# The second block's recurrence in chunks of four steps

### What does this kernel compute?

```python
# 16 sequences, T = 128
xi, z = split(layernorm(x) @ Win.T)
lam = exp(-8 * softplus(omega) * sigmoid(xi @ Wl.T + bl))
v = xi @ Wv.T + bv
h = xi[:, 0]
for t in range(1, T):
    vh = sum(v[t] * h);  vv = sum(v[t] * v[t])
    h = lam[t] * (h - 2 * v[t] * vh / vv) + (1 - lam[t]) * xi[t]
x = x + (silu(z) * h_all) @ Wout.T
```

### What does the change do?

The columns of xi, z, lambda, v and w are ordered by position in a chunk of four steps (position, group, chunk, sequence of the group). Ahead of the recurrence, VectorE makes the products of lambda inside a chunk and the states that a chunk reaches from a zero entering state; GpSimd makes products whose sums are the dots between positions of one chunk, and a small triangular solve on VectorE turns v into vectors u, so that the four scalars s of a chunk are u.h plus a known part, with h the state that enters the chunk. The reciprocal of v.v is taken of four columns a group (tokens on partitions) and spread by matmuls with the identity.

The recurrence then goes over 32 chunks: u*h, the two halves added on VectorE, one matmul with ones, the products of the scalars with the carried w, and a reduction of six terms to the next entering state. Entering states stay in PSUM. ScalarE copies the scalars to SBUF, and GpSimd turns them into drives in five pieces while the chunks go on. After the last chunk, VectorE makes all states again, position after position, in four groups; two groups are gated on GpSimd and two on VectorE. The states come with the opposite sign, and ScalarE negates Wout1.

```diff
+C4 = 4
+NC = T // C4
+KG = GB * NC
+PAIRS = ((1, 0), (2, 1), (3, 2), (2, 0), (3, 1), (3, 0))
+DRIVES = (0, 8, 16, 24, 30, 32)
...
-        vb = LN[:]
-        vw = R[:, 1:3, :, :].rearrange("p h s n -> p h (s n)")
-        rvv = R[:, 3, :, :].rearrange("p s n -> p (s n)")
-        at = lambda buf, t: buf.rearrange("p h (b t) -> p h b t", b=B)[:, :, :, t]
-        slot = lambda first, t: ps[:, first + t % 4, t // 4 * B:(t // 4 + 1) * B]
-        sq = LN
+        wc = xi
+        parts = lambda buf: buf.rearrange("p h (i g k) -> p h i g k", i=C4, g=NG)
+        pos = lambda buf, g: parts(buf)[:, :, :, g, :]
+        row = lambda buf, g: buf.rearrange("p (i g k) -> p i g k", i=C4, g=NG)[:, :, g, :]
+        mix = lambda ap: ap.rearrange("p (i k) -> p i k", i=C4)
+        sq = LN[:, 0, :].rearrange("p (j h i k) -> p j h i k", j=2, h=HI, i=C4)
+        s_sb = LN[:, 0, :]
+        carry = LN[:, 1, 0:HI * B * NC].rearrange("p (h k) -> p h k", h=HI)
+        prod = LN[:, 1, HI * B * NC:].rearrange("p (j w h k) -> p j w h k", j=2, w=2, h=HI)
+        kp = ew0[:].rearrange("p s w n -> p (s w n)").rearrange("p (h j k) -> p h j k", h=HI, k=KG)
+        r0 = R[:, 0, :, :].rearrange("p s n -> p (s n)")
+        ep = r0[:, 0:HI * 3 * KG].rearrange("p (h i k) -> p h i k", h=HI, i=3)
+        gl12 = r0[:, 768:768 + 4 * HI * KG].rearrange("p (j i h k) -> p j i h k", j=2, i=2, h=HI)
+        gl3 = R[:, 3, 0, :].rearrange("p (h k) -> p h k", h=HI)
+        cp = R[:, 1, :, :].rearrange("p s n -> p (s n)")
+        seq = R[:, 2, :, :].rearrange("p s n -> p (s n)")
+        u_tmp = seq[:, 0:768].rearrange("p (h j k) -> p h j k", h=HI, k=KG)
+        c_tmp = seq[:, 768:1024].rearrange("p (j k) -> p j k", k=KG)
+        uh = seq[:, 1024:1280].rearrange("p (s h n) -> p s h n", s=2, h=HI)
+        us = seq[:, 1280:1408].rearrange("p (s n) -> p s n", s=2)
+        ws = seq[:, 1408:1792].rearrange("p (s h b w) -> p s h b w", s=2, h=HI, w=C4 + 2)
+        h_all = ps[:, 6:8, :].rearrange("p a n -> p (a n)").rearrange("p (c h b) -> p c h b", c=NC, h=HI)
+        chunk = lambda buf, c: parts(buf)[:, :, :, :, GB * c:GB * c + GB]
+        ends = lambda buf, c: buf.rearrange("p h (g k) -> p h g k", g=NG)[:, :, :, GB * c:GB * c + GB]
+        in_time = lambda buf, g, h: buf[:, h, gcols(g)].rearrange("p (b c i) -> p i c b", b=GB, i=C4)
+        by_chunk = lambda g, h: (row(buf[:, h], g).rearrange("p i (c b) -> p i c b", b=GB) for buf in (vv, z1))
+        slot = lambda c: ps[:, c % 4, c // 4 * B * C4:(c // 4 + 1) * B * C4]
...
-            tok = lambda buf, g: buf[:, :, gcols(g)].rearrange("p h (b t) -> p h b t", b=GB)
-            for g in range(NG):
-                for buf, src, ready in ((vb, nb, "vv_mm"), (vw, ww, "w_done")):
-                    pool.wait_ge(S[ready], g + 1)
-                    if buf is vb:
-                        pool.wait_ge(S["nb_done"], g + 1)
-                    gp.memset(tok(buf, g)[:, 0, :, 0:1], 0.0)
-                    gp.tensor_tensor(tok(buf, g)[:, :, :, 1:T], tok(vv, g)[:, :, :, 1:T], tok(src, g)[:, :, :, 0:T - 1],
-                                     ALU.mult).then_inc(S["dots_in"], 1)
-                    pool.wait_ge(S["dots_in"], 2 * g + (1 if buf is vb else 2))
-                    gp.tensor_tensor(tok(buf, g)[:, 0, :, 1:T], tok(buf, g)[:, 0, :, 1:T], tok(buf, g)[:, 1, :, 1:T], ALU.add)\
-                        .then_inc(S["dots_sum"], 1)
-            def add_drive(t):
-                pool.wait_ge(S["r_lm"], t)
-                gp.tensor_tensor(grec[:, t % 2], lm[:, (t - 1) % 2, 0], at(nb, t), ALU.subtract).then_inc(S["r_g"], 1)
-            for t in range(1, T):
-                add_drive(t)
+            pool.wait_ge(S["xz_ev"], 4 * NG)
+            gp.memset(cp[:, 0:GT], 0.0)
+            for g in range(NG):
+                L, V, W, C = (pos(buf, g) for buf in (lam, vv, ww, wc))
+                pool.wait_ge(S["gl_done"], 3 * (g + 1))
+                if g:
+                    pool.wait_ge(S["ed_mm"], g)
+                gp.tensor_tensor(ep[:, :, 0], V[:, :, 1], pos(nb, g)[:, :, 0], ALU.mult)
+                for i in (1, 2):
+                    ins = gp.tensor_tensor(ep[:, :, i], V[:, :, i + 1], gl12[:, g % 2, i - 1], ALU.mult)
+                ins.then_inc(S["e_in"], 1)
+                pool.wait_ge(S["w_done"], g + 1)
+                if g:
+                    pool.wait_ge(S["kd_mm"], g)
+                gp.tensor_tensor(kp[:, :, 0:3], V[:, :, 1:4], W[:, :, 0:3], ALU.mult).then_inc(S["k_in"], 1)
+                step(gp.tensor_tensor(C[:, :, 0:3], L[:, :, 1:4], W[:, :, 0:3], ALU.mult))
+                gp.tensor_tensor(kp[:, :, 3:5], V[:, :, 2:4], C[:, :, 0:2], ALU.mult).then_inc(S["k_in"], 1)
+                pool.wait_ge(S["k_in"], 3 * g + 2)
+                step(gp.tensor_tensor(C[:, :, 0:2], L[:, :, 2:4], C[:, :, 0:2], ALU.mult))
+                gp.tensor_tensor(kp[:, :, 5], V[:, :, 3], C[:, :, 0], ALU.mult).then_inc(S["k_in"], 1)
+                pool.wait_ge(S["k_in"], 3 * g + 3)
+                gp.tensor_tensor(C[:, :, 0], L[:, :, 3], C[:, :, 0], ALU.mult).then_inc(S["wc_done"], 1)
+                pool.wait_ge(S["e_in"], g + 1)
+                pool.wait_ge(S["pl_done"], g + 1)
+                gp.tensor_tensor(V[:, :, 1], V[:, :, 1], L[:, :, 0], ALU.mult)
+                gp.tensor_tensor(V[:, :, 2], V[:, :, 2], prod[:, g % 2, 0], ALU.mult)
+                gp.tensor_tensor(V[:, :, 3], V[:, :, 3], prod[:, g % 2, 1], ALU.mult).then_inc(S["vp_done"], 1)
+            for k in range(len(DRIVES) - 1):
+                pool.wait_ge(S["s_copied"], DRIVES[k + 1])
+                cols = slice(GB * DRIVES[k], GB * DRIVES[k + 1])
+                width = cols.stop - cols.start
+                d, n = (buf.rearrange("p h (q k) -> p h q k", k=KG)[:, :, :, cols] for buf in (ww, nb))
+                sk = s_sb.rearrange("p (q k) -> p q k", k=KG)[:, :, cols]
+                step(gp.tensor_tensor(d, d, sk.unsqueeze(1).broadcast_to([P, HI, C4 * NG, width]), ALU.mult))
+                gp.tensor_tensor(d, d, n, ALU.add).then_inc(S["drive1"], 1)
+            pool.wait_ge(S["z_silu"], HI)
+            for g in range(HI):
+                pool.wait_ge(S["h_done"], g + 1)
+                for h in range(HI):
+                    gp.tensor_tensor(in_time(nb, g, h), *by_chunk(g, h), ALU.mult).then_inc(S["g1_pool"], 1)
...
+            def carry_last(g):
+                act.wait_ge(S["w_done"], g + 1)
+                sc.copy(pos(wc, g)[:, :, 3], pos(ww, g)[:, :, 3]).then_inc(S["w3_done"], 1)
+            def e_copy(g):
+                act.wait_ge(S["ed_mm"], g + 1)
+                sc.copy(row(cp, g)[:, 1:4], mix(bank(6)[:, 0, :])[:, 0:3]).then_inc(S["e_ev"], 1)
...
+            def last_local(c):
+                if c >= 2:
+                    act.wait_ge(S["r_h"], c - 1)
+                sc.copy(ws[:, c % 2, :, :, C4 + 1].rearrange("p h (g b) -> p h g b", b=GB), ends(gl3, c)).then_inc(S["g3_in"], 1)
+            act.wait_ge(S["gl_done"], 3 * NG)
+            act.wait_ge(S["vt_mm"], NG)
+            last_local(0)
+            for c in range(NC):
+                if c + 1 < NC - 1:
+                    last_local(c + 1)
+                act.wait_ge(S["s_mm"], c + 1)
+                if c < NC - 1:
+                    act.wait_ge(S["r_w"], 2 * c + 2)
+                sc.copy(s_sb.rearrange("p (q k) -> p q k", k=KG)[:, :, GB * c:GB * c + GB],
+                        slot(c).rearrange("p (q b) -> p q b", b=GB)).then_inc(S["s_copied"], 1)
+            for m in range(HI):
+                sc.mul(w["Wout1"][:, m, :], w["Wout1"][:, m, :], -1.0).then_inc(S["wo_neg"], 1)
...
-            def shift_v(g):
-                dve.wait_ge(S["dots_in"], 2 * (g + 1))
-                v.tensor_tensor(tok(vv, g)[:, :, :, 0:T - 1], tok(vv, g)[:, :, :, 1:T], tok(lam, g)[:, :, :, 0:T - 1],
-                                ALU.mult).then_inc(S["vl_done"], 1)
-            for g in range(NG):
+            def chunk_products(g):
+                L = pos(lam, g)
+                if g >= 2:
+                    dve.wait_ge(S["vp_done"], g - 1)
+                step(v.tensor_tensor(prod[:, g % 2, 0], L[:, :, 0], L[:, :, 1], ALU.mult))
+                step(v.tensor_tensor(prod[:, g % 2, 1], prod[:, g % 2, 0], L[:, :, 2], ALU.mult))
+                v.tensor_tensor(carry[:, :, g * KG:(g + 1) * KG], prod[:, g % 2, 1], L[:, :, 3], ALU.mult).then_inc(S["pl_done"], 1)
+            def states_within_chunk(g):
+                L, N = pos(lam, g), pos(nb, g)
+                if g >= 2:
+                    dve.wait_ge(S["e_in"], g - 1)
+                to = (gl12[:, g % 2, 0], gl12[:, g % 2, 1], gl3[:, :, g * KG:(g + 1) * KG])
+                for i in range(1, C4):
+                    before = N[:, :, 0] if i == 1 else to[i - 2]
+                    step(v.tensor_tensor(to[i - 1], L[:, :, i], before, ALU.mult))
+                    v.tensor_tensor(to[i - 1], to[i - 1], N[:, :, i], ALU.add).then_inc(S["gl_done"], 1)
```

(237 more changed lines are left out.)

11 lines of the change are left out of this document (7 added, 4 removed).

### What does the profiler show before the change?

One profiled execution on the slowest core, in us unless ns is written; L12 is line 12 of the kernel. 1 busy time (PEld: TensorE's weight loads), 2 busy tenths in 40 slices (PEclk: granted clock), 3 DMA queues, 4 the chain that ended last, 5 costly groups with the idle time before them and its releaser, 6 DMA issues.

```text
span 1143.3 us, 15921 instructions
## 1 busy us (share of the span) xinstructions
PE 986.6 (86%) x5754; PEld 734.3 (64%) x5754; DVE 864.4 (76%) x1840; ACT 534.4 (47%) x904; POOL 409.1 (36%) x448
## 2 busy tenths in 40 slices
PE   6666767677979999989779999889986899999998
PEld 4222323232768888876338888857665779999997
DVE  6689999998666555572868888868996478788886
ACT  6664646464543222236800000055663657767774
POOL 6188989898210010121742222253441001001110
PEclk9978989899979999998975555679999899999999
DMA  6000000000000010200000000000000000000001
GB/s 170 0 0 0 1 1 1 0 0 1 1 1 15 15 28 16 64 1 1 0 0 1 1 1 1 1 1 2 2 2 1 1 1 19 20 19 19 20 19 38
DMA packets 19865, 13.87 MB, mean 12 GB/s; under 512 B 3067, under 2 KB 18313, under 8 KB 19786
## 3 DMA queue, kind: packets, MB, share of 16 engines
q1 hardware_dynamic: 19786, 12.84, 4.0%
HBM read 11.79 MB, written 1.05 MB: 11 GB/s over the span
## 4 chain that ended last, share of the span: by engine, by line
PE 52%; DVE 16%; ACT 4%; issue 2%; POOL 1%; DVEq 0%; ACTq 0%
PE ps L1067 18%; PE ps L1061 16%; PE ps L1268 6%; DVE small L945 2%; PE ps L1230 2%; PE ps L1370 2%; DVE lm L902 2%; DVE G L948 1%; DVE rrec L908 1%; PE ps L1312 1%; DVE G L912 1%; PE ps L1261 1%; DVE sdot L906 1%; DVE stats L656 1%; PE ps L1302 1%
## 5 line engine op out<-in xcount | busy, mean ns | idle before, releaser
L1067 PE MATMUL ps<-xhl,whl 128*128 128x512 f32 x960 | 251.0, 412 | 13.0 <-DVE xhl L673 6.7
L1067 PEld LDWEIGHTS ps<-xhl,whl 128*128 128x128 f32 x960 | 182.0, 196 | 53.1 <-issue 12.1
L1268 PE MATMUL ps<-lm,ones 128*128 128x16 f32 x504 | 127.0, 376 | 11.6 <-DVE lm L902 8.2
L1268 PEld LDWEIGHTS ps<-lm,ones 128*128 128x128 f32 x504 | 115.4, 318 | 24.6 <-DVE lm L902 18.8
L1061 PEld LDWEIGHTS ps<-R,G 128*128 128x128 f32 x1024 | 119.0, 192 | 6.4 <-DVE G L991 4.1
L1061 PE MATMUL ps<-R,G 128*128 128x128 f32 x1024 | 119.7, 275 | 3.1 <-DVE G L991 3.1
L628 ACT ACTIVATE G<-ps,w_exp_bi 128x512 f32<-128x512 f32 x128 | 90.0, 703 | 65.9 <-PE ps L1067 54.9
L424 ACT ACTIVATE LN<-X,stats,rstd 128x128 f32<-128x128 f32 x48 | 21.1, 488 | 207.8 <-POOL stats L271 207.6
L307 POOL TENSOR_TENSOR R<-G,R 128x1024 f32<-128x1024 f32 x43 | 104.6, 2449 | 25.3 <-ACT R L478 25.1
L1103 PE MATMUL ps<-bc,sel 96*128 96x512 bf16 x128 | 48.9, 412 | 71.7 <-DVE R L780 26.6
L763 DVE TENSOR_TENSOR_SCAN R<-ps,R 128x1024 f32<-128x1024 f32 x43 | 97.5, 2278 | 9.6 <-POOL R L316 4.8
(11 more groups left out here) (228 smaller groups left out, 1782.6 us busy)
## 6 DMA issues: line engine op xcount, KB each, us to landing
ew<-in_w_dram SPq DMA_DIRECT2D x24, 128.0 KB, 2.2
R<-in_exp_wi_dram SPq DMA_DIRECT2D x8, 256.0 KB, 2.8
R<-in_exp_wo_dram SPq DMA_DIRECT2D x8, 256.0 KB, 3.2
X<-in_x_dram SPq DMA_DIRECT2D x4, 256.0 KB, 4.3
out_dram<-X SPq DMA_DIRECT2D x4, 256.0 KB, 2.3
w_ctxT<-in_ctxT_dram SPq DMA_DIRECT2D x1, 487.5 KB
ew<-in_sw_dram SPq DMA_DIRECT2D x3, 128.0 KB, 2.2
w_W_in<-in_W_in_dram SPq DMA_DIRECT2D x1, 256.0 KB, 4.6
```

The costliest lines, as they stand in the source:

```text
L1067: ins = mm(out, whl[:, wslot(n), i, m * P:(m + 1) * P], xhl[:, j, gcols(g)], start=k == 0, stop=k == 2)
L1268: ins = mm(slot(0, t), ones[:], lm[:, t % 2, 1, h, :], start=False, stop=h == HI - 1, skip_group_check=True)
```

### How long did it take before?

| | |
|---|---|
| time, median of 3 runs | 1146.97 us (1144.1 to 1147.93) |
| profiled execution, own time / span | 1145.01 / 1143.3 us |
| busy in the span: PE, DVE, ACT, POOL | 986.6, 864.4, 534.4, 409.1 us |
| the recurrence in the trace | from 583 to 731 us |
| first step's preparation, DVE | from 536.90 us |
| granted clock of TensorE: 520 to 583, 583 to 731, 731 to 760 us | 0.91, 0.54, 0.75 |

### What did the forecast say?

The serial recurrence was taken to own the span while it runs, mostly fixed cost of small operations. 1147 - 94 (recurrence) + 14 (preparation) + 13 (behind it) + 1 (permuted copies) = 1081 us, between 1062 and 1105.

### What happened to the run time?

Change in run time: +0.51%.

The changed kernel takes 1151.05 us (median of 7 runs, 1149.89 to 1152.76) where the kernel before takes 1144.56 us beside it: a ratio of 1.0051, 95% interval 1.0037 to 1.0065. It is slower by half a per cent. The profiled execution took 1150.28 us, with a span of 1148.5 us.

What follows compares the result with a forecast made beforehand.

Steps and rivals of the forecast that it cites:

- The preparation, forecast to grow by 14 us: Stage before the recurrence: GpSimd 11 to 14 us a group, VectorE about 12, against a rhythm of 11; grows about 14 us.
- the sum: Whole kernel: 1147 - 94 + 14 + 13 + 1 (permuted copies) = 1081 us.
- the remote slower case: Strided PSUM operands and GpSimd's drives stretch links to 3.5 us, preparation +60, replay 25: 1196 us; slower had chance 0.02.
- The recurrence was to save 94 us: Serial stage of 148.0 us: 32 links instead of 127 steps, 54 us for the stage, saving 94 us.
- A link of 1.7 us: One chunk of the recurrence: 0.32 + 0.22 + 0.35 + 0.32 + 0.35 us, and 0.15 us between them.
- the turn through TensorE: In each link of the recurrence: one 64-column matmul with its wait, 0.35 us.
- The 0.20 us wait of a step before: In the old recurrence, each step of four dependent VectorE operations waits about 0.20 us for two small matmuls.
- Behind the recurrence, 13 us: After the recurrence: 12 us of rebuilding behind 3 us of GpSimd's last drives, less 2 us returned by gating.
- The 32 operations that rebuild the states: After the recurrence: 32 serial operations of 256 elements, 0.36 us each, 12 us.
- The gating that VectorE was spared: After the recurrence: two groups gated on GpSimd during the rebuilding return 2 us.
- The slower side: Whole kernel slower than before: chance 0.02, against 0.97 for faster by over 0.3% and 0.01 for within 0.3%.
- The strongest contrary case: Links of 3.5 us (112 us) from strided PSUM operands and GpSimd's drives, preparation +60, replay 25: 1196 us; slower 0.02.

### Why was the prediction wrong?

The forecast was 1081 us, 1062 to 1105, and the kernel takes 1151.05. It had the recurrence, where the time was to be saved, right in direction and three quarters right in size, and missed what it costs to get there. Between the two kernels the recurrence gave 73.0 us; the preparation took back 58.9 and what stands behind the recurrence 19.1.

- **The preparation, forecast to grow by 14 us, grew by 58.9.** This is the step that failed, and the main cause of the outcome. It had been costed engine by engine, 11 to 14 us a group for GpSimd and 12 for VectorE, as if the engines worked beside each other and the fuller one set the rhythm. GpSimd's price was right (56.1 us, 14.0 a group). But in the trace the engines take turns: in 104.8 us VectorE is busy for 70.5, TensorE for 63.5 and GpSimd for 56.1. Runs that took parts out one after another show the parts: moving the small reciprocal ahead of a group's local states, with no work removed, brought the stage from 104.8 to 91.5 us and the kernel to 1136.8; leaving GpSimd's products out as well, 74.3 and 1119.7 us; leaving the triangular solve out as well, 62.2 and 1106.5 us. So, taken out in this order, 13.3 us were TensorE's queue standing for a reciprocal (6.39 and 12.37 us ahead of two groups' matmuls that spread it over the partitions) with the next group's matmuls behind it, 17.2 us GpSimd's products, and 12.1 us the solve. In another order the shares would differ: halving GpSimd's products with the reciprocal left in its place gave 10.0 us. TensorE's clock is in them too, granted at 0.75 in the changed kernel's stage and at 0.89 with all three changes. The last 16.3 us no run took out; TensorE is busy for 54 of the 62 us there, and the dots and spreads that the change adds hold 22 us of the chain that ended last.
- **GpSimd disturbs VectorE, which the sum put at nothing.** It priced GpSimd's operations beside a busy VectorE, but VectorE's as if they ran alone, at 12 us a group; only the remote slower case had links stretched by GpSimd. VectorE was busy for 17.6 us a group, and for 12.6 with GpSimd's products out. With GpSimd's products out, VectorE's busy time in the stage fell from 71.0 to 50.2 us for the same operations: local-state operations took 0.43 us alone and up to 1.92 us beside GpSimd. The Trainium skill says it on the page "SBUF — State Buffer", section "Who interferes with whom": a VectorE instruction with both inputs in SBUF contends with a GpSimd instruction that reads SBUF. The traces agree: the operations that were stretched have both inputs in SBUF.
- **The recurrence was to save 94 us and saved 73.** 32 links took 54 us in the forecast and 74.8 in the trace (640.14 to the end of the last add at 714.89). A link of 1.7 us was estimated, and an undisturbed one takes 2.14. The vector operations were right within 0.1 us each; the turn through TensorE was put at 0.35 us and takes 0.78 at the granted clock of 0.50 (0.53 in two links that another run had at 0.90). The 0.20 us wait of a step before was read as the price of a matmul. But in the kernel before a step's matmul worked on a product made a whole step earlier, and 0.20 us was what of it stuck out; a link in the new chain has no such lead. That is 0.43 us x 32 = 13.8 us. The other 7.5 us are adds held by GpSimd's drives: 0.459 us on average, 0.225 in a run with the drives left out, x 32; there the links took 67.2 us.
- **Behind the recurrence, 13 us were forecast and 19.1 came.** That is the 16.5 us to the residual add and a wait of 2.6 us for the last drives, which was forecast as 3. The 32 operations that rebuild the states took 17.9 us (717.53 to 735.46), 0.46 us from one to the next where 0.36 had been estimated, and 3.2 us more beside GpSimd's gating of the first two groups. The gating that VectorE was spared gave back 1.4 us, where 2 had been put.
- **The slower side had been priced.** The strongest contrary case had the preparation grow by 60 us, which is what happened, but tied it to links of 3.5 us and a 25 us rebuilding that did not come, and it had a chance of 2%. With the preparation alone corrected, from +14 to +58.9, the sum would have given 1126 us; the recurrence (20.8 us) and what is behind it (6.1 us) make most of the other 25, less the 2.4 us by which the kernel before was faster than the 1147 that the sum began with.

### What carries over to other kernels?

When a change shortens a serial chain by doing work ahead of it, follow one group of that work through every queue, in order, before adding up engines: an in-order queue that waits for a small result holds everything behind it, and moving one 0.18 us instruction was worth 13.3 us here. A wait seen in a pipelined loop is what sticks out of an operation, not its price; look at which step's data the operation works on before using it in a loop without a lead. Before moving work to GpSimd beside a VectorE chain, look for the chain's operations with both inputs in SBUF: here those were stretched from 0.22 us to as much as 2.03, and those with one input in PSUM were not.

### What did the runs show of the hardware that was not expected?

- A VectorE instruction with two SBUF inputs waited for the whole of a GpSimd instruction that reads SBUF: the add that started at 657.86 us, 0.37 us behind GpSimd's, ended 0.08 us behind it, after 2.03 us. The links' products and reductions, with one SBUF input, never changed (382 to 392 ns and 360 to 363 ns over 31 links). The page "SBUF — State Buffer" of the Trainium skill, section "Who interferes with whom", has the shared port pair as an exclusive lock, kept for the whole instruction; by that rule, the trace agrees.
- The clock shows in a chain of small matmuls. In the run with GpSimd's products and the solve left out, the recurrence began at a granted clock of 0.90, the 2.4 GHz level for nearly all of the stretch, and the first two links took 1.89 us (598.39, 600.28, 602.17); from 602.4 us on it was 0.50, the 1.2 GHz level, and the links took 2.14. TensorE had been busy for 54 of the 62 us before, and was busy for less than half of the time in the links. Two rows of the second and third link of that run:

```profile
600.88 0.43 PE L1448 MATMUL ps<-R,ones 128*128 128x64 f32 x2 [1.23 <-DVE R L1040]
...
602.77 0.69 PE L1448 MATMUL ps<-R,ones 128*128 128x64 f32 x2 [1.23 <-DVE R L1040]
```

- Taking the sums of squares as one-column matmuls saved TensorE nothing. The 16 instructions of a group take as long as the four of 512 columns did, 1.84 and 1.88 us. In the timeline of the kernel before:

```profile
533.01 1.88 PE L1239 MATMUL ps<-LN,ones 128*128 128x512 f32 x4
```

and of the changed kernel:

```profile
531.48 1.84 PE L1385 MATMUL ps<-ones,LN 128*128 128x1 f32 x16
```
